# Message phase of a four-layer graph kernel: contexts as three products of high and low parts, and a new order of the cycle

### What does this kernel compute?

```python
for l in range(L):                                   # L = 2
    m_left = jnp.einsum('bsh,oh->bso', h, W_left[l])
    m_right = jnp.einsum('bsh,oh->bso', h, W_right[l])
    u_left = jnp.einsum('bih,bjh->bij', h, m_left) / temper
    u_right = jnp.einsum('bih,bjh->bij', h, m_right) / temper
    u = u_left * adj_tri + u_left * diag_mask + u_right * jnp.swapaxes(adj_tri, 1, 2)
    delta_exp_u = jnp.exp(u) * adj
    attention = delta_exp_u / (jnp.sum(delta_exp_u, axis=2, keepdims=True) + 1e-10)
    h_lin = jnp.einsum('bsh,oh->bso', h, W_lin[l]) + b_lin[l]
    ctx = jnp.matmul(attention, h_lin)
    h = jax.nn.relu(_layer_norm(ctx, ln_a[l], ln_b[l]))
```

### Which lines change?

A context becomes three F32R matmuls of 386 columns through `product`. For it ACT writes the high part of lin (per graph) and of delta (per pair), POOL the low part of lin, DVE the low part of delta. B2's contexts and its layer-norm statistics move to the next turn of the cycle, A2's contexts stand between messages of B2, and A2's second linear product comes ahead of these messages.

```diff
-        nc.tensor.matmul(self.ctx[:, 0:D + 1], self.E[:, g, :], self.lin[:, g, :], start=True, stop=True
-                         ).then_inc(self.ctx_full.sem, 1)
+        product(nc, self.ctx[:, 0:D + 2], [(self.E_split.hi[:, g, :], self.E_split.lo[:, g, :])],
+                [(self.lin.hi[:, g, :], self.lin.lo[:, g, :])]).then_inc(self.ctx_full.sem, 1)
...
+    def act_high_lin(self, act, k, g):
+        n = 6 + g
+        act.wait_ge(self.free[n % 2].sem, at(self.free[n % 2], k, n // 2 + 1))
+        self.nc.scalar.activation(self.lin.hi[:, g, 0:D], self.lin_f[:, g, :], ACT.Copy).then_inc(self.lin_hi_ready.sem, 1)
+
+    def act_high_delta(self, act, k):
+        act.wait_ge(self.E_ready.sem, at(self.E_ready, k, 1))
+        self.nc.scalar.activation(self.E_split.hi[:, :, :], self.E[:, :, :], ACT.Copy).then_inc(self.E_hi_ready.sem, 1)
...
+    def dve_low_delta(self, dve, k):
+        dve.wait_ge(self.E_hi_ready.sem, at(self.E_hi_ready, k, 1))
+        self.nc.vector.tensor_tensor(self.E_split.lo[:, :, :], self.E[:, :, :], self.E_split.hi[:, :, :].bitcast(F32),
+                                     ALU.subtract).then_inc(self.E_lo_ready.sem, 1)
...
+    def pool_low_lin(self, pool, k, g):
+        pool.wait_ge(self.lin_hi_ready.sem, at(self.lin_hi_ready, k, g + 1))
+        self.nc.gpsimd.tensor_tensor(self.lin.lo[:, g, 0:D], self.lin_f[:, g, :], self.lin.hi[:, g, 0:D].bitcast(F32),
+                                     ALU.subtract).then_inc(self.lin_lo_ready.sem, 1)
...
@@ PE
-            def cycle_2(k, more):
-                A2.pe_messages(pe, k + 1, 0, 1)
+            def cycle_2(k, more, late):
                 B2.pe_transpose_h(pe, k)
+                if late:
+                    B2.pe_context(pe, k - 1, 0)
                 A2.pe_messages(pe, k + 1, 1, 0)
+                if late:
+                    B2.pe_context(pe, k - 1, 1)
                 A2.pe_messages(pe, k + 1, 1, 1)
                 A2.pe_linear(pe, k + 1, A2.weights[2], 0, 6)
                 B2.pe_messages(pe, k, 0, 0)
                 B2.pe_messages(pe, k, 0, 1)
                 A2.pe_scores(pe, k + 1)
+                A2.pe_linear(pe, k + 1, A2.weights[2], 1, 7)
                 B2.pe_messages(pe, k, 1, 0)
+                A2.pe_context(pe, k + 1, 0)
                 B2.pe_messages(pe, k, 1, 1)
-                A2.pe_linear(pe, k + 1, A2.weights[2], 1, 7)
-                A2.pe_context(pe, k + 1, 0)
-                B2.pe_scores(pe, k)
-                A2.pe_context(pe, k + 1, 1)
                 if more:
                     A2.pe_transpose_h(pe, k + 2)
+                A2.pe_context(pe, k + 1, 1)
                 B2.pe_linear(pe, k, B2.weights[2], 0, 6)
+                B2.pe_scores(pe, k)
                 B2.pe_linear(pe, k, B2.weights[2], 1, 7)
-                B2.pe_context(pe, k, 0)
                 if more:
                     A2.pe_messages(pe, k + 2, 0, 0)
-                B2.pe_context(pe, k, 1)
+                    A2.pe_messages(pe, k + 2, 0, 1)
...
@@ DVE
             def cycle_2(k, parity, more, B, before):
-                B2.dve_low_h(dve, k)
+                late = B is B2
+                if late:
+                    B2.dve_context(dve, k - 1, 0)
                 if more:
                     norm2.dve_moments(dve, k + 2, parity)
+                B2.dve_low_h(dve, k)
+                if late:
+                    B2.dve_context(dve, k - 1, 1)
+                A2.dve_lin(dve, k + 1, 0)
                 B.dve_normalise(dve, before)
-                A2.dve_lin(dve, k + 1, 0)
+                if more:
+                    norm2.dve_xhat(dve, k + 2)
                 A2.dve_weighted(dve, k + 1, 1 - parity)
                 A2.dve_delta_t(dve, k + 1, 1 - parity)
-                if more:
-                    norm2.dve_xhat(dve, k + 2)
                 A2.dve_lin(dve, k + 1, 1)
+                A2.dve_low_delta(dve, k + 1)
                 A2.dve_context(dve, k + 1, 0)
-                B2.dve_weighted(dve, k, parity)
                 A2.dve_context(dve, k + 1, 1)
-                B2.dve_delta_t(dve, k, parity)
-                B2.dve_lin(dve, k, 0)
                 if more:
                     A2.dve_low_h(dve, k + 2)
+                B2.dve_lin(dve, k, 0)
+                B2.dve_weighted(dve, k, parity)
                 B2.dve_lin(dve, k, 1)
-                B2.dve_context(dve, k, 0)
+                B2.dve_delta_t(dve, k, parity)
                 A2.dve_normalise(dve, k + 1)
-                B2.dve_context(dve, k, 1)
+                B2.dve_low_delta(dve, k)
...
@@ POOL
                 if more:
                     A2.pool_w(pool, k + 2, parity)
-                B2.pool_w(pool, k + 1, 1 - parity)
+                A2.pool_low_lin(pool, k + 1, 0)
                 if late:
                     B2.final(pool, nc.gpsimd, k - 1)
+                A2.pool_low_lin(pool, k + 1, 1)
+                B2.pool_w(pool, k + 1, 1 - parity)
+                B2.pool_low_lin(pool, k, 0)
+                B2.pool_low_lin(pool, k, 1)
```

More of the change, by code:

```diff
@@ L1326, in __init__, with sb @@
     def __init__(self, core, ctx, tag):
-        def sb(name, shape):
-            return ctx.enter_context(core.nc.sbuf_tensor(f"{tag}_{name}", shape, F32))
+        def sb(name, shape, dt=F32):
+            return ctx.enter_context(core.nc.sbuf_tensor(f"{tag}_{name}", shape, dt))
         self.adjT = sb("adjT", [P, 2, G, P])
         self.mT = sb("mT", [P, C, G, 2, P])
-        self.lin = sb("lin", [P, G, D + 1])
+        self.lin_f = sb("lin", [P, G, D])
+        self.lin = Split(sb("lin_hi", [P, G, D + 2], F32R), sb("lin_lo", [P, G, D + 2], F32R))
+        self.E = Split(sb("delta_hi", [P, G, P], F32R), sb("delta_lo", [P, G, P], F32R))
         self.w = sb("w", [P, 2, G, 2, P])
@@ L1358, in __init__ @@
             self.adjT, self.mT, self.lin, self.w, self.uw = own.adjT, own.mT, own.lin, own.w, own.uw
-            self.u, self.std = own.u, own.std
+            self.u, self.std, self.lin_f, self.E_split = own.u, own.std, own.lin_f, own.E
         self.full = [sig(f"ring_full{j}", 4) for j in range(2)]
@@ L1376, in __init__ @@
         else:
+            self.E_hi_ready = sig("delta_hi_ready", 1)
+            self.E_lo_ready = sig("delta_lo_ready", 1)
+            self.lin_hi_ready = sig("lin_hi_ready", G)
+            self.lin_lo_ready = sig("lin_lo_ready", G)
             self.w_ready = sig("w_ready", 2)
@@ L1550, in pe_gather @@
         if g == 0:
-            pe.wait_ge(self.E_ready.sem, at(self.E_ready, k, 1))
-        n = 6 + g
-        pe.wait_ge(self.free[n % 2].sem, at(self.free[n % 2], k, n // 2 + 1))
+            pe.wait_ge(self.E_lo_ready.sem, at(self.E_lo_ready, k, 1))
+        pe.wait_ge(self.lin_lo_ready.sem, at(self.lin_lo_ready, k, g + 1))
         pe.wait_ge(self.ctx_free.sem, at(self.ctx_free, k, g))
-        nc.tensor.matmul(self.ctx[:, 0:D + 1], self.E[:, g, :], self.lin[:, g, :], start=True, stop=True
-                         ).then_inc(self.ctx_full.sem, 1)
+        product(nc, self.ctx[:, 0:D + 2], [(self.E_split.hi[:, g, :], self.E_split.lo[:, g, :])],
+                [(self.lin.hi[:, g, :], self.lin.lo[:, g, :])]).then_inc(self.ctx_full.sem, 1)
     def act_h(self, act, k):
@@ L1716, in dve_lin @@
         dve.wait_ge(self.full[n % 2].sem, at(self.full[n % 2], k, n // 2 + 1))
-        nc.vector.tensor_tensor(self.lin[:, g, 0:D], self.ring[n % 2][:, 0:D], self.biases[0], ALU.add
+        nc.vector.tensor_tensor(self.lin_f[:, g, :], self.ring[n % 2][:, 0:D], self.biases[0], ALU.add
                                 ).then_inc(self.free[n % 2].sem, 1)
@@ L2006, in _ @@
             A2.pe_messages(pe, 1, 0, 0)
+            A2.pe_messages(pe, 1, 0, 1)
             splits2.wait_all_split(pe)
-            for k, _, more in steps(pe, NP):
-                cycle_2(k, more)
+            cycle_2(0, True, False)
+            for k, _ in late_steps(pe, NP):
+                cycle_2(k, True, True)
+            cycle_2(NP - 2, False, True)
             B2.pe_transpose_h(pe, NP - 1)
+            B2.pe_context(pe, NP - 2, 0)
             B2.pe_messages(pe, NP - 1, 0, 0)
+            B2.pe_context(pe, NP - 2, 1)
             B2.pe_messages(pe, NP - 1, 0, 1)
@@ L2047, in cycle_2 @@
             def cycle_2(k, more, late):
-                A2.act_messages(act, k + 1, 0, 1)
                 B2.act_h(act, k)
                 A2.act_messages(act, k + 1, 1, 0)
+                A2.act_messages(act, k + 1, 1, 1)
+                if more:
+                    norm2.act_rstd(act, k + 2)
                 if late:
                     B2.act_rstd(act, k - 1)
-                A2.act_messages(act, k + 1, 1, 1)
+                A2.act_high_lin(act, k + 1, 0)
                 B2.act_messages(act, k, 0, 0)
                 B2.act_messages(act, k, 0, 1)
-                if more:
-                    norm2.act_rstd(act, k + 2)
                 A2.act_exp_u(act, k + 1)
+                A2.act_high_delta(act, k + 1)
+                A2.act_high_lin(act, k + 1, 1)
```

(62 more changed lines are left out.)

### What did one profiled run look like?

The page is one execution under the profiler, slowest core; times in us unless marked ns, Lnnn a source line. Parts: engine busy times, 40 slices in busy tenths (PEclk is TensorE's granted clock), DMA queues, the critical chain, the costliest instruction groups (busy, mean ns, idle before and its releaser), DMA issues. The chain is left out here.

```text
span 3127.6 us, 81063 instructions
## 1 busy us (share of the span) xinstructions
PE 3034.6 (97%) x27200; PEld 2785.5 (89%) x27200; DVE 2433.6 (78%) x5046; ACT 1646.1 (53%) x5686; POOL 1069.7 (34%) x1097
## 2 busy tenths in 40 slices
PE   7999999998999999999999999999999979999998
PEld 7999999987999999999988999999999869999997
DVE  6888888885888788878886777777777767887876
ACT  6778778773333323332333333333333348888887
POOL 3333333322444344434443222222122223444443
PEclk9999999999999999999999999999999989999999
DMA  4111111102111111111112111111111111111110
GB/s 146 43 46 40 43 46 40 44 28 91 36 34 39 40 36 33 39 40 36 32 41 75 46 43 50 50 50 50 50 50 50 36 38 55 52 53 48 52 54 33
DMA packets 145231, 149.21 MB, mean 48 GB/s; under 512 B 9745, under 2 KB 142737, under 8 KB 145169
## 3 DMA queue, kind: packets, MB, share of 16 engines
q1 hardware_dynamic: 145168, 148.42, 15.2%
HBM read 98.05 MB, written 50.33 MB: 47 GB/s over the span
## 5 line engine op out<-in xcount | busy, mean ns | idle before, releaser
L854 ACT ACTIVATE l_probs<-l_s,l_s_shift 128x128 f32<-128x128 f32 x1536 | 594.0, 396 | 8.9 <-DVE l_s_shift L1009 8.7
L861 ACT ACTIVATE l_probsT<-l_back 128x512 f32<-128x512 f32 x384 | 216.7, 599 | 162.6 <-PE l_back L696 162.6
L854 ACT ACTIVATION_READ_ACCUMULATOR l_probs<-l_s,l_s_shift 128x1 f32 x1536 | 299.9, 195 | 0.0
L111 PE MATMUL second_ring<-graph_weight_hi,second_hT_hi 128*128 128x384 f32 x768 | 282.5, 368 | 0.3 <-DVE second_hT_lo L1629 0.3
L111 PE MATMUL first_ring<-graph_weight_hi,first_hT_hi 128*128 128x384 f32 x768 | 267.5, 348 | 0.2 <-DVE first_hr L1684 0.2
L1000 DVE TENSOR_TENSOR l_s<-l_SO,l_bias 128x1536 f32<-128x1536 f32 x128 | 224.7, 1756 | 47.5 <-PE l_SO L687 36.5
L113 PE MATMUL first_ring<-graph_weight_hi,first_hT_lo 128*128 128x384 f32 x768 | 258.7, 337 | 0.0
L112 PE MATMUL first_ring<-graph_weight_lo,first_hT_hi 128*128 128x384 f32 x768 | 258.3, 336 | 0.0
L113 PE MATMUL second_ring<-graph_weight_hi,second_hT_lo 128*128 128x384 f32 x768 | 258.2, 336 | 0.0
L112 PE MATMUL second_ring<-graph_weight_lo,second_hT_hi 128*128 128x384 f32 x768 | 257.8, 336 | 0.0
L1826 POOL TENSOR_SCALAR second_t<-second_t 128x768 f32<-128x768 f32 x63 | 174.9, 2776 | 236.3 <-DVE second_t L1776 236.3
(11 more groups left out here) (222 smaller groups left out, 9482.0 us busy)
## 6 DMA issues: line engine op xcount, KB each, us to landing
x_mid<-x SPq DMA_DIRECT2D x96, 384.0 KB, 2.5
x<-x_mid SPq DMA_DIRECT2D x96, 384.0 KB, 3.2
x<-in_x SPq DMA_DIRECT2D x32, 384.0 KB, 3.2
out<-x SPq DMA_DIRECT2D x32, 384.0 KB, 2.5
l_adj<-in_adj SPq DMA_DIRECT2D x64, 128.0 KB, 2.9
first_adj<-in_adj SPq DMA_DIRECT2D x64, 128.0 KB, 2.3
second_adj<-in_adj SPq DMA_DIRECT2D x64, 128.0 KB, 2.1
first_adjT<-in_adjT SPq DMA_DIRECT2D x32, 128.0 KB, 2.5
```

What stands on the lines that cost most here:

```text
L111: nc.tensor.matmul(out, lh, rh, start=c == 0, stop=False)
L854: ins = nc.scalar.activation(probs[:, g, r, c, :], s[:, g, r, c, :], ACT.Exp, bias=s_shift[:, g, r, c:c + 1], accum_out=s_sum[:, g, c, r:r ...
L861: nc.scalar.activation(probsT[:, g, c].rearrange("p r k -> p (r k)"), back[slot][:, :], ACT.Copy).then_inc(back_free[slot].sem, 1)
```

### How long did it take before?

| what | value |
|---|---|
| time, median of 3 runs | 3132.33 us |
| the profiled execution, its own time | 3129.45 us |
| its span in the profile | 3127.6 us |
| PE (matmuls) busy | 3034.6 us, 97% |
| DVE busy | 2433.6 us, 78% |
| ACT busy | 1646.1 us, 53% |
| POOL busy | 1069.7 us, 34% |
| POOL `second_t<-second_t`, 63 times | 174.9 us, mean 2776 ns |

### Did it help?

Slower: a run takes 4.7% more time than it did.

The changed kernel takes 3276.18 us (median of 4 runs, 3274.74 to 3282.62) against 3131.58 us before, measured beside it (4 runs). The ratio is 1.0467, 95% interval 1.045 to 1.0483: 4.7% slower, 145 us.

What follows compares the result with a forecast made beforehand. PE bounds the message phase: cheaper contexts save 15 us (3117 us if PE stays full), but 0.8 us waits over 31 cycles give back 25 us, making 3142; some worse cycles make it 3144 us, range 3114 to 3172.

Steps and rivals of the forecast that it cites:

- PE sets the time in the phase: Message phase: PE is busy 100 us in 100 at full granted clock, so the time is the sum of PE's work.
- A context as three F32R matmuls saves 0.12 us: PE, each context: three F32R matmuls take about 0.52 us where a context took 0.64 us.
- The 15 us of saving: PE, 128 contexts at 0.12 us each: saves 15 us, giving 3117 us if PE stays full.
- POOL's add will hold the low delta, and PE waits 0.8 us a turn for it: Message phase: POOL's add at about 14.0 to 15.8 us delays DVE's low delta; 0.8 us over 31 cycles costs 25 us.
- the prediction's own chain: One cycle: normalisation at some 10.7 us, add about 3.2 us later, over the low delta, for which PE then waits.
- The forecast's own two figures, 16.1 and 15.4: Us after the cycle begins: DVE's low delta ends at about 16.1, PE arrives at 15.4 for A2's first context.
- The second stage's normalisation ends 10.7 us after the turn begins: DVE: B2's later contexts push the normalisation to some 10.7 us into the cycle, just ahead of A2's weighted sum.
- the meeting of the normalisation with POOL's low part of lin: DVE and POOL: lin's new low parts might hold the normalisation too, making PE's wait more than 0.8 us a cycle.
- The range's upper end of 3172 us: Whole kernel: top of the range 3114 to 3172 us; slower by over 0.2% was given chance 0.57.
- its worse form of 1.6 us: PE's wait in a cycle if delta itself is caught by POOL's add: 1.6 us, expected in some cycles.
- The strongest counter-case: Add clears low delta, or DVE is 0.8 us sooner; PE stays full, 3117 us. Faster by over 0.2%: chance 0.30.

### Why the kernel became slower, and where the prediction failed

**The main cause.** The new order put VectorE's input statistics for pair k + 2 in front of work that every engine needs, while the load of x that they wait for is held in SyncE's list by the second stage's delta, which the same order moved late in the turn. VectorE waits 2.8 us a turn for that load; the low part of the second stage's h, its normalisation and the first stage's weighted sum stand behind it, PE behind those, and the scores and the delta that release the next load behind PE: the ring closes, and a turn takes 31.2 us and more instead of 27.0. With the statistics and ScalarE's two small operations on them moved back behind the first stage's lin, and nothing else changed, the kernel took 3178.8 us, 97 of the 145 us less. Three smaller things went with the same edit and are in the 97 us: a meeting of the normalisation with POOL's low part of lin (0.8 us a turn of VectorE's time), a wait of ScalarE for the statistics (2.1 us a turn, now 0.8) and falls of the granted clock (last section). With only the store moved ahead of the second stage's adjacency load in SyncE's list, so that x came earlier, the wait for x fell to 1.25 us a turn and the kernel took 3252.0 us, 24 us less. With the new order but the contexts left as one F32 matmul, with none of the added copies, the kernel took 3184.7 us, still 55 us above before, and waited 2.6 us a turn for x.

**The second cause.** POOL's residual add of 1.82 us lies over VectorE's low delta and holds it: 1.66 us instead of 0.43. With the add cut to 16 of 384 columns (the others lack its contribution) on top of the moved statistics the kernel took 3143.0 us, 36 us less again; with the add cut alone it took 3231.4 us, 45 us less.

Step by step:

- *PE sets the time in the phase.* Right for the kernel before (600 us busy in 600, in the middle of the phase), and it no longer held after: 533 of 600.
- *A context as three F32R matmuls saves 0.12 us.* Right where the engine is fed: in the kernel with statistics moved and add cut, the three stand between messages in 0.53 us (starts 2007.18 to 2007.71), against 0.64. After F32 transposes or a wait the first of the three takes 0.25 to 0.28 us to the next start instead of 0.17, so in that kernel the four contexts of a turn take 0.61, 0.53, 1.05 (with its wait) and 0.60 us from start to next start, 2.8 us in all; before they took 0.64 to 0.75 us each, 2.8 us as well. The 15 us of saving were therefore not seen even there: from the fourth turn on a turn takes 27.00 us on average, against 26.98 before.
- *POOL's add will hold the low delta, and PE waits 0.8 us a turn for it.* Right in kind: the low delta took 1.66 us against 0.43. The size was half of what came: PE waited 1.7 us a turn in the changed kernel, and 1.5 us with the statistics moved. There the prediction's own chain can be laid beside the trace, counted from PE's transposes at 2014.02: PE is ready for the context at 15.5 us (forecast 15.4), the normalisation ends at 11.4 (10.7) and the low delta at 16.8 (16.1). The forecast's own two figures, 16.1 and 15.4, make 0.7 us and not 0.8.
- *The second stage's normalisation ends 10.7 us after the turn begins.* This is the step that failed. The prediction has no term for a wait for x anywhere in VectorE's list: it put at nothing, without a reason, the load that the input statistics need, though the new order moves that load later and the statistics earlier. In the trace after, VectorE waited 2.91 us for x, and the normalisation ended at 2034.25 us, 14.6 us after PE's transposes at 2019.69 and so 3.9 us later than forecast. Another 0.8 us of these is the meeting of the normalisation with POOL's low part of lin, which the prediction named as possible. The same delay made PE wait 1.9 us a turn for the low part of h, a wait that the prediction had no term for.
- *The range's upper end of 3172 us.* It leaves 1.8 us a turn above 3117 us, room for one wait of PE a turn in its worse form of 1.6 us. There were two waits, 3.6 us together, and behind some of them a lower clock (last section); 3276 lies far outside. Even with the statistics moved, and so without the wait for x, the kernel took 3178.8 us: PE waited 1.5 us a turn for the low delta, and the phase began slowly (see below).

The direction was right, and for a part of the reason: with the statistics moved the changed kernel was still 48 us slower than the kernel before, and 36 of these went when the add was cut. The larger part of the 145 us came from a wait that the prediction did not have. The strongest counter-case, that PE stays full and the time is 3117 us, was reached by none of the runs.

What stays open: the last 12 us, with statistics moved and add cut, are not assigned by a run. Its trace shows where they are: the first three turns of the phase take 34.0, 31.1 and 29.8 us, 94.9 together, where the kernel before took 81.6, and from there on the two are equal. PE waits in these turns up to 3.5 us for the low delta and 3.3 us for the first stage's normalised rows. What in the new order makes the start slow was not tested. Also not tested is a load of x moved ahead of the second stage's adjacency load in SyncE's list, with the statistics left where the change put them.

### What carries over to other kernels?

When work is moved within in-order lists, follow every list that waits on it, the one that issues transfers too: here one wait on a delta in SyncE's list carried a store and a load of x with it. Then ask of each operation that is moved forward whether its input will have landed, not only whether it fits; a wait in an in-order list is paid by all that stands behind it. And where an engine is full today, the second engine's spare share (75% busy) says little about a new chain through it: the ring of waits closed with no engine over 89% busy.

### What did the runs show of the hardware?

- **Which work of POOL holds VectorE.** A tensor_tensor of DVE with both inputs in SBUF was held by POOL's tensor_tensor: 1.66 us instead of 0.43. The same form was not held by POOL's relu, a tensor_scalar. DVE's and POOL's timelines of the changed kernel:

```profile
2004.77 0.43 DVE L1720 TENSOR_TENSOR first_u<-first_uw 128x256 f32<-128x256 f32 x1
...
2006.59 1.68 DVE L1732 TENSOR_TENSOR first_delta_lo<-first_delta,first_delta_hi 128x256 fp32r<-128x256 f32 x1
```

```profile
2003.05 2.82 POOL L1854 TENSOR_SCALAR second_t<-second_t 128x768 f32<-128x768 f32 x1 [1.67 <-DVE second_t L1798]
2006.15 1.84 POOL L1859 TENSOR_TENSOR x<-x,second_t 128x768 f32 x1 [0.28 <-POOL second_t L1854]
```

The weighted sum lies inside the relu and keeps its 0.43 us; the low delta starts inside the add and ends 0.28 us after it. POOL's low part of lin, also a tensor_tensor, held the second stage's sum of weighted scores in the same way, 1.01 us on average instead of 0.43. VectorE's xhat, a tensor_scalar, took 723 ns on average where the relu starts beside it, against 475 ns before, where POOL was idle; no run changes the relu alone, so that it holds xhat is not shown. The Trainium skill (page "SBUF — State Buffer", section "Who interferes with whom") says that a DVE instruction with two SBUF inputs contends with a GpSimd instruction that reads SBUF. The add agrees with that. The relu reads SBUF too and does not show it here; the measurement decides, with the reserve that spans on POOL are rough.

- **The clock can fall behind a wait of 2 us.** In the changed kernel PE stopped for 2.11 us up to 1997.17 us, and the granted clock of the stretch behind the stop was 0.51 of full, the level of 1.2 GHz. Busy time by stretch:

```profile
1995.00:1997.00 2.00, 0.07 (x1) 0.00 (x0) 1.83 (x6) 0.50 (x2) 0.00 (x0) 1.00 0.00 0
1997.00:2000.50 3.50, 3.33 (x15) 3.33 (x16) 3.08 (x11) 0.99 (x3) 0.48 (x1) 0.51 0.00 0
```

There a message's matmuls start 0.21 us apart instead of 0.12. The length of the stop alone does not decide it: stops of 2.00 us (up to 2028.39) and 2.38 us (up to 2039.88) were followed by the full clock, one of 1.79 us (up to 2092.39) by 0.55 over the next 3 us.

What a fall costs depends on its place. The turn with the fall at 1997 took 31.3 us, no more than the turn after it, which had none. The turn from 2066.65 to 2099.45 had one behind PE's wait for the low delta too, and took 32.8 us:

```profile
2066.65:2099.45 32.80, 28.83 (x258) 27.32 (x257) 23.48 (x52) 13.04 (x30) 10.02 (x11) 0.90 0.13 40
```

Seven of the 31 turns took 32.6 to 32.9 us. At 1.5 us each that is an estimate of 11 of the 145 us. The kernel with the statistics moved, with stops of at most 1.5 us, had a granted clock of 1.00 through the same 600 us.
